# A gated recurrence of 256 steps: where the gates' results lie, and which PSUM banks z and y use

**Profiler page.** How to read it: one execution, slowest core, us unless ns; L and a number is a source line. 1 busy time by engine, 2 the same in 40 slices (tenths; PEclk the granted TensorE clock), 3 DMA queues, 4 the chain that set the end, 5 groups by cost and what they waited for, 6 DMA issues and landing times.

```text
span 555.5 us, 90106 instructions
## 1 busy us (share of the span) xinstructions
PE 541.3 (97%) x41140; PEld 481.0 (87%) x41140; DVE 317.9 (57%) x1929; ACT 329.1 (59%) x1800; POOL 0.2 (0%) x4
## 2 busy tenths in 40 slices
PE   6599999999999999999999999999999999999997
PEld 6588888888888888888888888888888888888886
DVE  1265565565565565565565565565565565556554
ACT  2356656656656656656656656656656656656654
POOL 0000000000000000000000000000000000000000
PEclk9899999999999999999999999999999999999999
DMA  5111111111111111111111111111111111111111
GB/s 166 28 47 44 51 47 44 51 47 45 50 46 46 50 46 47 49 45 47 50 44 47 51 43 47 51 43 47 51 43 47 52 43 47 52 43 47 52 43 48
DMA packets 57880, 27.64 MB, mean 50 GB/s; under 512 B 6928, under 2 KB 56976, under 8 KB 57872
## 3 DMA queue, kind: packets, MB, share of 16 engines
q1 hardware_dynamic: 56736, 26.63, 17.1%
q10 hardware_dynamic: 1136, 0.89, 0.5%
HBM read 18.98 MB, written 8.52 MB: 50 GB/s over the span
## 4 chain that ended last, share of the span: by engine, by line
PE 97%; issue 2%; ACT 0%; DVE 0%; DVEq 0%; ACTq 0%
PE r_ps L239 35%; PE c_ps L239 28%; PE z_ps L239 24%; PE y_ps L239 11%; ACT c_ps L151 0%; DVE u_sb L225 0%; DVE o_sb L209 0%; DVE h_sb L230 0%; ACT c_sb L186 0%; ACT r_ps L151 0%; ACT z_ps L151 0%; DVE ones_sb L197 0%; DVEq L208 0%; ACTq L160 0%
## 5 line engine op out<-in xcount | busy, mean ns | idle before, releaser
L239 PE MATMUL z_ps<-xt_sb,wx_sb 128*32 128x64 f32 x4128 | 163.1, 221 | 1.7 <-issue 1.7
L176 ACT ACTIVATE r_sb<-r_ps 128x32 f32<-128x32 f32 x512 | 91.3, 197 | 122.4 <-PE r_ps L239 122.4
L239 PE MATMUL c_ps<-xt_sb,wx_sb 128*32 128x64 f32 x4128 | 163.5, 222 | 0.0
L220 DVE TENSOR_TENSOR rh_sb<-r_sb,h_sb 128x32 f32<-128x32 f32 x512 | 90.0, 193 | 116.5 <-ACT r_sb L176 116.4
L239 PE MATMUL z_ps<-h_sb,whz_sb 128*32 128x32 f32 x8192 | 125.7, 199 | 1.4 <-issue 1.4
L239 PE MATMUL c_ps<-rh_sb,whh_sb 128*32 128x32 f32 x8192 | 126.0, 201 | 1.0 <-issue 1.0
L225 DVE SCALAR_TENSOR_TENSOR u_sb<-z_sb,c_sb 128x32 f32<-128x32 f32 x512 | 75.3, 188 | 72.7 <-ACT c_sb L186 72.7
L239 PEld LDWEIGHTS z_ps<-h_sb,whz_sb 128*32 128x32 f32 x8192 | 110.6, 109 | 1.5 <-issue 1.5
L239 PE MATMUL r_ps<-xt_sb,wx_sb 128*32 128x64 f32 x4128 | 107.3, 219 | 1.2 <-ACT c_ps L151 1.2
L186 ACT ACTIVATE c_sb<-c_ps 128x32 f32<-128x32 f32 x512 | 74.3, 197 | 56.4 <-PE c_ps L239 41.6
L239 PE MATMUL y_ps<-whq_sb,h_sb 128*32 128x128 f32 x2064 | 107.2, 275 | 0.3 <-DVE h_sb L230 0.3
(11 more groups left out here) (27 smaller groups left out, 357.5 us busy)
## 6 DMA issues: line engine op xcount, KB each, us to landing
xt_sb<-in_xt_dram SPq DMA_DIRECT2D x130, 64.0 KB, 1.7
xres_sb<-in_xr_dram SPq DMA_DIRECT2D x130, 64.0 KB, 1.8
out_dram<-o_sb SPq DMA_DIRECT2D x130, 64.0 KB, 1.6
wx_sb<-in_wx_dram SPq DMA_DIRECT2D x2, 256.0 KB, 3.4
wx_sb<-in_wx_dram ACTq DMA_DIRECT2D x1, 256.0 KB, 4.2
whz_sb<-in_whz_dram SPq DMA_DIRECT2D x1, 256.0 KB, 4.5
whr_sb<-in_whr_dram ACTq DMA_DIRECT2D x1, 256.0 KB, 5.1
whq_sb<-in_whq_dram SPq DMA_DIRECT2D x1, 256.0 KB, 5.9
```

Of the source, the lines that this page charges most:

```text
L176: nc.scalar.activation(r_sb[:, o], r_ps[:, o, here], ACT.Sigmoid).then_inc(s_r[o], 1)
L220: nc.vector.tensor_tensor(rh_sb[:, k], r_sb[:, k], old[:, k], ALU.mult).then_inc(s_rh[k], 1)
L239: return nc.tensor.matmul(ps, weights, moving, start=start, stop=False, skip_group_check=True, **kw)
```

**Starting point.**

- time, median of 3: 557.21 us
- the profiled execution's own time: 557.34 us
- its span: 555.5 us
- PE busy, PEld busy: 541.3 us (97%), 481.0 us (87%)
- DVE busy, ACT busy: 317.9 us (57%), 329.1 us (59%)
- PEclk, most slices: 9 tenths or more
- rh_sb, mean of one (32 elements): 193 ns
- zh_sb, mean of one (64 elements): 225 ns
- DVE rh_sb waits for ACT r_sb: 116.4 us, 257 times
- DVE u_sb waits for ACT c_sb: 72.7 us, 257 times
- PEld r_ps waits for DVE u_sb: 59.3 us, 254 times

**Computes.**

```python
Z = sigmoid(xz + H @ Whz.T + bhz)
R = sigmoid(xr + H @ Whr.T + bhr)
H_tilda = tanh(xh + R * H @ Whh.T + bhh)
H_new = Z * H + (1.0 - Z) * H_tilda
Y = H_new @ Whq.T + bhq          # xz, xr, xh = x @ W.T + b, for every step
```

**Patch.**

`r_sb` and `c_sb` go; ScalarE writes both results to `act_ps`, two PSUM banks, one for each half, and VectorE reads them there. To have the two banks, z of both chunks shares one bank, and so does y. TensorE's z pieces with x, one of which stood before c and one after, both stand after c now and wait for ScalarE's z sigmoid; the seed of z waits for them (`s_xz_ps`), and TensorE waits for it ahead of the z products. The seed of y moves in ScalarE's order from behind z's sigmoid to before it, in the odd steps. `s_y_ps` is counted in every step, and the residual's wait goes by that count. VectorE's r h waits for r alone, no longer for h as well. (Lines of declarations, warm-up and the end are left out.)

```diff
@@ -58,18 +58,18 @@
         o_sb = sb("o_sb", [P, 2, P])
 
         h_sb = sb("h_sb", [P, K, SLOTS, B])
-        r_sb = sb("r_sb", [P, K, B])
         rh_sb = sb("rh_sb", [P, K, B])
         z_sb = sb("z_sb", [P, K, B])
         zh_sb = sb("zh_sb", [P, K, B])
-        c_sb = sb("c_sb", [P, K, B])
         u_sb = sb("u_sb", [P, K, B])
 
 
         r_ps = banks("r_ps", K)
         c_ps = banks("c_ps", K)
-        z_ps = [banks(f"z_ps{p}", 1) for p in range(2)]
-        y_ps = [banks(f"y_ps{p}", 1) for p in range(2)]
+
+        z_ps = banks("z_ps", 1)
+        y_ps = banks("y_ps", 1)
+        act_ps = banks("act_ps", K)
 
         s_wx = [sem(f"s_wx{gate}") for gate in (R, N, Z)]
         s_whz = sem("s_whz")
@@ -151,10 +152,10 @@
                 return nc.scalar.copy(ps, b_sb[:, :, gate:gate + 1].to_broadcast([P, K, W]))
 
             def z_view(p):
-                return z_ps[p][:, 0, 0:K * W].rearrange("p (o c) -> p o c", o=K)
+                return z_ps[:, 0, K * W * p:K * W * p + K * W].rearrange("p (o c) -> p o c", o=K)
 
             def seed_y(p):
-                return nc.scalar.copy(y_ps[p][:, 0, 0:P], bq_sb[:])
+                return nc.scalar.copy(y_ps[:, 0, P * p:P * p + P], bq_sb[:])
 
             act.wait_ge(s_bias, 1)
             act.wait_ge(s_warm, 1)
@@ -173,23 +174,25 @@
                     here = slice(B * u, B * u + B)
                     for o in range(K):
                         act.wait_ge(s_r_ps[o], t + 1)
-                        nc.scalar.activation(r_sb[:, o], r_ps[:, o, here], ACT.Sigmoid).then_inc(s_r[o], 1)
+                        nc.scalar.activation(act_ps[:, o, 0:B], r_ps[:, o, here], ACT.Sigmoid).then_inc(s_r[o], 1)
                     if s == 0:
                         seed(r_ps[:, :, W * (1 - p):W * (1 - p) + W], R).then_inc(s_seed_r, CS)
+                    else:
+                        act.wait_ge(s_res, t + CS)
+                        seed_y(p).then_inc(s_seed_y, CS)
                     act.wait_ge(s_z_ps, t + 1)
                     nc.scalar.activation(z_sb[:], z_view(p)[:, :, B * s:B * s + B], ACT.Sigmoid).then_inc(s_z, 1)
-                    if s == CS - 1:
-                        act.wait_ge(s_res, t + CS)
-                        seed_y(p).then_inc(s_seed_y, CS)
                     for o in range(K):
                         act.wait_ge(s_c_ps[o], t + 1)
-                        nc.scalar.activation(c_sb[:, o], c_ps[:, o, here], ACT.Tanh).then_inc(s_c[o], 1)
+                        nc.scalar.activation(act_ps[:, o, B:2 * B], c_ps[:, o, here], ACT.Tanh).then_inc(s_c[o], 1)
                     if s == CS - 1:
 
                         act.wait_ge(s_xt[p], (i + 2) * DMA)
                         for o in range(K):
                             act.wait_ge(s_c[o], t + 1)
                         seed(c_ps[:, :, W * p:W * p + W], N).then_inc(s_seed_c, CS)
+
+                        act.wait_ge(s_xz_ps, t + 1)
                         seed(z_view(p), Z).then_inc(s_seed_z, CS)
 
         @block.vector
@@ -203,10 +206,10 @@
                 nc.vector.memset(h_sb[:, k, CS], 0.0).then_inc(s_h[k], 1)
             nc.vector.memset(res_seen[:], 0.0).then_inc(s_res, CS)
 
-            def residual(p, chunk, row_dmas):
+            def residual(p, y_count, row_dmas):
                 dve.wait_ge(s_rows[p], row_dmas)
-                dve.wait_ge(s_y_ps, chunk + PAD + 1)
-                nc.vector.tensor_tensor(o_sb[:, p], y_ps[p][:, 0, 0:P], xres_sb[:, p], ALU.add).then_inc(s_res, CS)
+                dve.wait_ge(s_y_ps, y_count)
+                nc.vector.tensor_tensor(o_sb[:, p], y_ps[:, 0, P * p:P * p + P], xres_sb[:, p], ALU.add).then_inc(s_res, CS)
 
             with dve.Fori(0, NIT) as i:
                 for u in range(SLOTS):
@@ -214,24 +217,25 @@
                     p, s = divmod(u, CS)
                     old = h_sb[:, :, (u - 1) % SLOTS]
                     new = h_sb[:, :, u]
+
                     for k in range(K):
-                        dve.wait_ge(s_h[k], t + 1)
                         dve.wait_ge(s_r[k], t + 1)
-                        nc.vector.tensor_tensor(rh_sb[:, k], r_sb[:, k], old[:, k], ALU.mult).then_inc(s_rh[k], 1)
+                        nc.vector.tensor_tensor(rh_sb[:, k], act_ps[:, k, 0:B], old[:, k], ALU.mult).then_inc(s_rh[k], 1)
                     dve.wait_ge(s_z, t + 1)
                     nc.vector.tensor_tensor(zh_sb[:], z_sb[:], old, ALU.mult).then_inc(s_zh, 1)
                     for k in range(K):
                         dve.wait_ge(s_c[k], t + 1)
-                        nc.vector.scalar_tensor_tensor(u_sb[:, k], z_sb[:, k], 1.0, c_sb[:, k],
+                        nc.vector.scalar_tensor_tensor(u_sb[:, k], z_sb[:, k], 1.0, act_ps[:, k, B:2 * B],
                                                        ALU.subtract, ALU.mult, reverse0=True).then_inc(s_u[k], 1)
                     dve.wait_ge(s_zh, t + 1)
                     for k in range(K):
                         dve.wait_ge(s_u[k], t + 2)
                         nc.vector.tensor_tensor(new[:, k], zh_sb[:, k], u_sb[:, k], ALU.add).then_inc(s_h[k], 1)
                     if s == 0:
-                        residual(p, i * 2 + p - PAD, i * (2 * DMA) + DMA)
+                        residual(p, t + 1, i * (2 * DMA) + DMA)
+            dve.wait_ge(s_seed_y, T + 1)
             for p in range(2):
-                residual(p, NC + p - PAD, NIT * (2 * DMA) + DMA)
+                residual(p, T + CS * p, NIT * (2 * DMA) + DMA)
 
         @block.tensor
         def _(pe):
@@ -248,7 +252,7 @@
             def x_piece(p, gate, piece):
                 o, k = divmod(piece, K)
                 if gate == Z:
-                    ps, cols = z_ps[p][:, 0], slice(W * o, W * o + W)
+                    ps, cols = z_ps[:, 0], slice(K * W * p + W * o, K * W * p + W * o + W)
                 else:
                     ps, cols = (r_ps if gate == R else c_ps)[:, o], slice(W * p, W * p + W)
                 return columns(ps, cols, wx_sb[:, gate], k, o, xt_sb[:, p, k])
@@ -257,7 +261,7 @@
 
                 for j in range(NQ):
                     half, step = divmod(j, CS)
-                    last = mm(y_ps[p][B * j:B * j + B, 0, 0:P], h_sb[:, k, CS * p + step], whq_sb[:, k, P * half:P * half + P],
+                    last = mm(y_ps[B * j:B * j + B, 0, P * p:P * p + P], h_sb[:, k, CS * p + step], whq_sb[:, k, P * half:P * half + P],
                               tile_position=(0, B * j))
                 return last
 
@@ -309,14 +313,14 @@
                     if s == 0:
                         pe.wait_ge(s_seed_c, t + 1)
                     x_piece(q, N, pieces[0])
+                    if s == 0:
+                        pe.wait_ge(s_seed_z, t + 1)
                     for o in range(K):
                         for k in range(K):
-                            z_mm = columns(z_ps[p][:, 0], slice(W * o + B * s, W * o + B * s + B), whz_sb, k, o, old[:, k])
+                            first_col = K * W * p + W * o + B * s
+                            z_mm = columns(z_ps[:, 0], slice(first_col, first_col + B), whz_sb, k, o, old[:, k])
                     z_mm.then_inc(s_z_ps, 1)
                     x_piece(q, N, pieces[1])
-                    if s == 0:
-                        pe.wait_ge(s_seed_z, t + 1)
-                    x_piece(q, Z, pieces[0])
 
                     for k in range(K):
                         pe.wait_ge(s_rh[k], t + 1)
@@ -325,7 +329,10 @@
                             if k == K - 1:
                                 c_mm.then_inc(s_c_ps[o], 1)
 
-                    x_piece(q, Z, pieces[1])
+                    pe.wait_ge(s_z, t + 1)
+                    for piece in pieces:
+                        xz_mm = x_piece(q, Z, piece)
+                    xz_mm.then_inc(s_xz_ps, 1)
                     if s == 0:
                         pe.wait_ge(s_seed_r, t + 1)
                     for piece in pieces:
@@ -335,18 +342,17 @@
                     pe.wait_ge(s_zh, t + 1)
                     for k, o in AHEAD:
                         r_part((u + 1) % SLOTS, k, o, zh_sb[:, k])
+
                     if s == 0:
                         pe.wait_ge(s_seed_y, t + 1)
-                    y_mm = y_piece(q, s)
-                    if s == CS - 1:
-                        y_mm.then_inc(s_y_ps, 1)
+                    y_piece(q, s).then_inc(s_y_ps, 1)
 
             pe.wait_ge(s_seed_y, T + 1)
             for k in range(K):
                 pe.wait_ge(s_h[k], T + 1)
+            pe.wait_ge(s_res, T + 2 * CS)
             for k in range(K):
-                y_mm = y_piece(1, k)
-            y_mm.then_inc(s_y_ps, 1)
+                y_piece(1, k).then_inc(s_y_ps, 1)
 
 
 def kernel(x, cond_1024, L0_cond_Wxz, L0_cond_bxz, L0_cond_Whz, L0_cond_bhz, L0_cond_Wxr, L0_cond_bxr,
```

More of the change, by code:

```diff
@@ L96, in gru_kernel @@
         s_y_ps = sem("s_y_ps")
+        s_xz_ps = sem("s_xz_ps")
         s_r = [sem(f"s_r{o}") for o in range(K)]
@@ L267, in _ @@
```

(8 more changed lines are left out.)

**Outcome.** The edit saved 3.1% of the run time.

The changed kernel takes 540.43 us (median of four, 539.75 to 541.82) against 557.86 us for the kernel before in the same comparison: a ratio of 0.969, 95% interval 0.9662 to 0.9718, about 17.4 us less.

A forecast was written before the change was run, and what follows sets the result against it. The prediction took a loop through three engines, not TensorE's columns, to bound each step. From 557 us it took 18 us for the wait and 8 us for PSUM output: 531 us, range 512 to 556 us.

The forecast's parts named there:

- the 18 us of the wait: Hop from r sigmoid to r h: VectorE's wait for `s_h` beside `s_r` costs 0.07 us, times 256 steps, 18 us.
- the further 8 us: Both hops from ScalarE to VectorE: ScalarE's output in PSUM saves an estimated 0.015 us per hop, two hops, 8 us.
- a loop through three engines: Each time step: r sigmoid, r h, `whh` load, tanh, `u`, next load, with `whr` ahead of the sigmoid, bounds the kernel.
- summed the loop to 2.07 us: Whole loop of a step, including 0.43 us of `whr` ahead of the sigmoid: about 2.07 us, 256 times.
- VectorE loses nothing by reading PSUM: VectorE's reads of r and c: PSUM operands should take as long as SBUF operands, so no loss.
- a row, a sum that reads PSUM: VectorE's sum reading PSUM in the profile: 292 ns at 128 elements, against 291 for SBUF operands.
- Moving eight loads behind the candidate's products (c): Update-gate x loads on TensorE, after c: take 0.1 of 0.22 us idle time; 0.12 us stays, so no loss.
- The seed of y delays z's sigmoid by 0.27 us in odd steps: ScalarE's order in odd steps: y's seed delays z by 0.27 us, as r's seed does in even ones; z has time.

**Why the prediction was right, and where it missed 9 us.**

The main cause of the measured outcome is one wait: VectorE's multiplication r h waited for h as well as for r, though h was long there. With this wait taken away and nothing else changed, the kernel took 539.81 us against 558.06, and the full change took 540.43 against 557.86. The rest of the change won and lost the same amount. The forecast was 531 us: the 18 us of the wait came, and the further 8 us were earned and lost again at one place in the loop.

- **The kernel is bound by a loop through three engines, not by TensorE's 97%.** Right. Making one VectorE instruction start 0.07 us earlier in each of 256 steps (2.08 to 2.01 us) gave 18.3 us, with the same matmuls. The prediction summed the loop to 2.07 us; its terms give 1.62 + 0.43 = 2.05, and in ordinary steps the last one is 0.46. The forecast does not depend on it.
- **The second wait costs 0.07 us, so 18 us.** Right. The reasoning was that two equal hops (from the start of ScalarE's instruction to the start of VectorE's that uses its result), sigmoid to r h and tanh to `u`, both behind a 197 ns producer, took 0.30 and 0.23 us and differed in the program by one wait, though h had been ready for long. With an already fulfilled second wait put on `u` instead, that hop went from 0.23 to 0.30 us and the kernel back to 558.02 us. The traces show what costs the time. With two waits in the program one of them, the one for ScalarE's result, is an instruction of its own ahead of the operation: deleting the line took 512 instructions out of the program (90106 to 89594), two a step, and the operation had started 0.066 us behind that instruction. The Trainium skill, in Perfetto Trace Analysis, Identifying Dependency Chains, says that instructions that wait on several engines may have separate wait instructions put ahead of them; the trace agrees, with 512 of them. Whether it costs the same when the wait that comes last is not the separate one was not tried.
- **VectorE loses nothing by reading PSUM, ScalarE saves 0.015 us a hop, 8 us.** Right in size: ScalarE fell from 197 to 182 ns, r h is at 192 ns (193 before) and `u` at 185 (188 before). For VectorE the prediction had a row, a sum that reads PSUM; the 0.015 us were an estimate for which it gave none, and that they came out to the nanosecond is luck. The Trainium skill, in ScalarE: Activation LUTs, ACT is a hardware spline evaluator, says that ScalarE writes faster to PSUM than to SBUF; the trace agrees, by 15 ns. The Trainium skill, in Perfetto Trace Analysis, Optimizing Scalar/DVE Operations, gives VectorE about 65 ns more overhead on PSUM; no such difference is in these durations, where each operation still has one operand in SBUF and writes to SBUF.
- **Moving eight loads behind the candidate's products (c) leaves 0.12 us of TensorE's idle time, so the order costs nothing.** This step failed. It took the idle time for the same in every step. At the turn of its loop, once in four steps, TensorE needs 0.25 us or more between the last y load of a step and the next load, most of it under a branch of 0.21 us, and the idle time was what hid it. Before, the gap was 0.22 us in ordinary steps and 0.26 at most turns (0.30 at some), and nearly all of the difference was made up in the loads behind it. With only the wait dropped and these loads moved, the turn step grew by 0.08 us and the kernel took 5.9 us more than with the wait dropped alone (545.68 against 539.81). In the full change it is 2.12 against 1.97 us: 0.15 x 64 = 9.6 us, and 531 + 9.6 is 540.6.
- **The seed of y delays z's sigmoid by 0.27 us in odd steps, and z has that time.** The result was right, the delay was not there: z's sigmoid starts 0.52 us behind r's in odd and even steps, before and after. What was left out is that TensorE now waits for z itself, before it adds to the shared bank. From its first load for c to its first z load with x it is 0.28 us with the order alone changed and 0.34 us in the full change, where z's sigmoid ended at 302.18 and the loads began at 302.24. In ordinary steps this takes a part of the idle time: 0.05 us are left between the y loads and the load of `u`, not 0.12. At the turn nothing is left, so it adds about 0.06 us there. By this estimate the 0.15 us of the turn are 0.08 for the order, 0.06 for z and 0.015 for the earlier `u`. With r h's wait put back into the changed kernel r h is later, z is in time (0.28 us again), and the turn costs 0.13 us.

When the wait was put back into the changed kernel, the other parts were seen by themselves: 556.46 against 558.06 us, a gain of 0.3%. They make three steps in four 0.04 us shorter and the one at the turn 0.09 us longer.

**What to carry to other kernels.**

In a latency-bound loop compare hops of the same kind: where one takes longer between the same engines, look at the number of waits of the instruction, and drop a wait that another one already implies. Here r is computed from h, so whoever has waited for r has h. The number of instructions at the head of the profile's page tells whether a wait became an instruction of its own. Before work is moved into an engine's idle time, look at that time in every step of the loop body, and above all at the turn of the loop, where it may already be in use. A small and regular gap that the profile puts down to the last producer can be the engine's own.

**What the runs showed of the hardware.**

- A VectorE instruction with two waits started 0.07 us later than with one, though one of the two had been fulfilled 0.2 us before or longer. The wait that came last was an EVENT_SEMAPHORE instruction of 21 ns, and the operation started 0.066 us behind its start. Two places in the loop gave the same figure.
- The turn of TensorE's loop left 0.25 to 0.31 us without a weight load in each kernel whose body was four steps, and 0.25 or 0.26 at most turns where ordinary steps had less than that; its branch took 0.21 us. The gap moved with the loop when this was rotated.
- A body of about 2,570 TensorE instructions ran 2.4 times as long as one of 1,290, with 6.28 MB on the instruction queue against 0.10 MB, 4.5 us for the branch against 0.21, and a granted clock of 0.76 against 1.0. The Trainium skill, in Runtime: NRT & Kernel Launch, Instruction fetch mechanics, gives TensorE room for 2,048 instructions; the two bodies lie on either side of that, which agrees, and its remark there that unrolling is preferred to control flow did not hold for this body, written out twice.
- Code run for the first time is slow here even in a short loop: the first steps of the kernel after took 3.8 to 5.9 us from tanh to tanh, where later ones take 2.0 us. With TensorE's loop rotated, so that two steps stand ahead of it and two behind, steps 4 and 5 took 3.8 and 4.2 us instead of 2.0 and the very last one 3.5; the kernel took 9.5 us more.
